# A factorisation-machine tower on one core: the first-layer weights' loads, GpSimd's gather schedule, the place of the sums and ScalarE's banks in the first group

### What does this kernel compute?

```python
# B=1024 rows, F=39 features, D=16, M=128
e = stack([tbl_f[ids[:, f]] for f in range(39)], axis=1)      # (B, 39, 16)
x0 = xk = e
for W in (f0, f1, f2):                  # (39*39,128), (128*39,128), (128*39,128)
    z   = einsum('bfd,bgd->bfgd', x0, xk).reshape(b, f * g, d)
    cur = einsum('bpd,pm->bmd', z, W)                          # (B, 128, 16)
    outs.append(cur); xk = cur
z = sum(concatenate(outs, axis=1), axis=-1)                    # (B, 384)
h = relu(concatenate([z, dense_ctx], 1) @ W_top1 + b_top1)
h = relu(h @ W_top2 + b_top2)
y = h @ W_top3
```

### What does the change do?

- w0 is read rotated from its own place for the first 20 features; only the parts that wrap around are copied to DRAM first, with 19 x 19 blocks in place of whole matrices.
- The small tables' loads are shared half and half by SyncE's and ScalarE's queues, and the second half of w1 is no longer held until x0 is gathered.
- VectorE prepares the first weights ahead of its last pick, and spreads w1's low parts otherwise.
- GpSimd issues 15 of group 1's gathers in the head (18 before) and the other 24 ahead of the sums of tiles 1 to 7 (21 ahead of those of 1 to 6 before). The counts for group 2 come out as before.
- For layer 0 of the quads 1 to 4, `sum_x1` follows `x1_low` directly, two slots sooner.
- ScalarE takes four banks (15 features) of a tile in the first group (three, 12 features, before), VectorE 24 (27 before), and GpSimd's sum has 17 slabs (14 before).

```diff
+WRAP = F - ROT + 1
-ACT_BANKS, FIRST_ACT_BANKS = (1, 4, 6, 9), (1, 4, 7)
+ACT_BANKS, FIRST_ACT_BANKS = (1, 4, 6, 9), (1, 4, 6, 9)
+LOW_AT = {0: range(0, 3), 2: (3, 4), 3: (5,), 4: (6,), 5: (7,), 6: (8, 9)}
-THIRD_LAST, THIRD_PER_TILE = 8, 2
+EARLY_TILES = TILES - GATHER_FROM
+SECOND, THIRD = (15, 15, 19, 22, 26, 29, 33, 36, 39), (12, 16, 19, 23, 26, 29, 33, 36, 39)
...
-            load_small(sp, range(0, n_small, 3))
-            sp.dma_start(w0_cols[:, 0:F, :], src).then_inc(w0_in, 16)
-            sp.dma_start(w0_cols[:, F:F + ROT - 1, :], src[:, 0:ROT - 1, :]).then_inc(w0_in, 16)
...
+            load_small(sp, range(0, n_small, 2))
+            def rotated(flat, first, features, row, step, dst):
+
                 for r in range(RPC):
                     n = len(range(r, ROT, RPC))
                     rows = bass.AP(tensor=flat.tensor, offset=flat.offset + r * step * M,
...
+                                   ap=[[row * M, features], [RPC * step * M, n], [1, M]])
+                    sp.dma_start(dst[F * r + first:F * r + first + features, 0:n, :], rows).then_inc(v_in, 16)
+
+            src, n = w0.rearrange("(f g) m -> f g m", g=F), F - WRAP
+            sp.dma_start(w0_cols[:, 0:n, :], src[WRAP:F, WRAP:F, :]).then_inc(w0_in, 16)
+            sp.dma_start(w0_cols[:, n:2 * n, :], src[WRAP:F, 0:n, :]).then_inc(w0_in, 16)
...
+            rotated(w0, 0, WRAP, F + 1, 1, va)
+            rotated(w0, 0, WRAP, F + 1, F, vb)
+            sp.wait_ge(w0_in, 16 * 4)
+            rotated(w0_cols.rearrange("f g m -> (f g) m"), WRAP, n, 2 * n + 1, 1, va)
+            rotated(w0_rows.rearrange("f g m -> (f g) m"), WRAP, n, n + 1, n, vb)
...
-                if k:
-
-                    x0_is_gathered(sp, 0)
...
+            x0_is_gathered(sp, 0)
             sp.wait_ge(zeroed, 3)
...
+                if g == 1 or g == 2:
+                    done = SECOND if g == 1 else THIRD
+                    return done[0] * n // EARLY_TILES if n <= EARLY_TILES else done[n - EARLY_TILES]
...
-                    if i < (THIRD_LAST if j == 1 else GATHER_LAST) and j + 1 < GROUPS:
+                    if i < (len(SECOND) - 1 if j < 2 else GATHER_LAST) and j + 1 < GROUPS:
...
-            load_small(act, [i for i in range(n_small) if i % 3])
+            load_small(act, range(1, n_small, 2))
...
-                    x1_low(due(j, s, X1L_AT)[0])
-                if due(j, s, S0_AT):
+                    n = due(j, s, X1L_AT)[0]
+                    x1_low(n)
+                    if is_whole(n):
+
+                        sum_x1(n)
+                if due(j, s, S0_AT) and not is_whole(due(j, s, S0_AT)[0]):
...
             for n in range(PICKS):
                 pick_rows(n)
...
+                if n == PICKS - 2:
+                    first_weights()
+            first_weights_low()
+            w1_low(LOW_AT[0])
...
-                if c == 2:
-                    w1_low(W1_PARTS[1][:2])
-            w1_low(W1_PARTS[1][2:])
+                if c > 0 and c in LOW_AT:
+                    w1_low(LOW_AT[c])
```

More of the change, by code:

```diff
@@ L226, in build @@
         onehot_t = onehot_t[0:SMALL_ROWS]
-        w0_cols = nc.dram_tensor("w0_cols", (F, F + ROT - 1, M), FP32).ap()
-        w0_rows = nc.dram_tensor("w0_rows", ((F + ROT - 1) * F, M), FP32).ap()
+        w0_cols = nc.dram_tensor("w0_cols", (F - WRAP, 2 * (F - WRAP), M), FP32).ap()
+        w0_rows = nc.dram_tensor("w0_rows", (2 * (F - WRAP), F - WRAP, M), FP32).ap()
         x0_rows = nc.dram_tensor("x0_rows", (P, D, FX), FP32).ap()
@@ L407, in _ @@
             sp.dma_start(ident[:], c_ident).then_inc(ident_in, 16)
-            load_small(sp, range(0, n_small, 3))
-            src = w0.rearrange("(f g) m -> f g m", g=F)
-            sp.dma_start(w0_cols[:, 0:F, :], src).then_inc(w0_in, 16)
-            sp.dma_start(w0_cols[:, F:F + ROT - 1, :], src[:, 0:ROT - 1, :]).then_inc(w0_in, 16)
[L414 to L418, removed]
+            load_small(sp, range(0, n_small, 2))
+            def rotated(flat, first, features, row, step, dst):
                 for r in range(RPC):
@@ L421, in _ @@
                     rows = bass.AP(tensor=flat.tensor, offset=flat.offset + r * step * M,
-                                   ap=[[row * M, F], [RPC * step * M, n], [1, M]])
-                    sp.dma_start(dst[F * r:F * (r + 1), 0:n, :], rows).then_inc(v_in, 16)
+                                   ap=[[row * M, features], [RPC * step * M, n], [1, M]])
[3 more added lines that the diff above has]
+            sp.dma_start(w0_cols[:, n:2 * n, :], src[WRAP:F, 0:n, :]).then_inc(w0_in, 16)
+            sp.dma_start(w0_rows[0:n, :, :], src[WRAP:F, WRAP:F, :]).then_inc(w0_in, 16)
+            sp.dma_start(w0_rows[n:2 * n, :, :], src[0:n, WRAP:F, :]).then_inc(w0_in, 16)
+            rotated(w0, 0, WRAP, F + 1, 1, va)
[3 more added lines that the diff above has]
+            rotated(w0_rows.rearrange("f g m -> (f g) m"), WRAP, n, n + 1, n, vb)
             sp.dma_start(ids_all[:, 1:GROUPS, :], ids[P:B, :].rearrange("(j p) f -> p j f", p=P)).then_inc(ids_in, 16)
             for k, banks in enumerate(W1_PARTS):
-                if k:
-                    x0_is_gathered(sp, 0)
                 fs = slice(FPB * banks[0], min(F, FPB * (banks[-1] + 1)))
@@ L995, in w1_low, with first_weights, first_weights_low @@
                     dve.tensor_tensor(w1_lo[:, cols], w1_stage[:, cols], w1_hi[:, cols].bitcast(FP32), ALU.subtract).then_inc(w1_lo_ready, 1)
+            def first_weights():
+                dve.wait_ge(v_in, 16 * 4 * RPC)
+                for c in range(CHUNKS):
+                    dve.tensor_tensor(vs[0:rows_of(c), c, :], va[0:rows_of(c), c, :], vb[0:rows_of(c), c, :], ALU.add).then_inc(v_prep, 1)
+                dve.wait_ge(v_prep, CHUNKS)
+                dve.tensor_scalar(vs[0:F, 0, :], vs[0:F, 0, :], 0.5, None, ALU.mult).then_inc(v_prep, 1)
+                dve.wait_ge(v_prep, CHUNKS + 1)
+                dve.nop().then_inc(v_prep, 1)
+            def first_weights_low():
+                dve.wait_ge(v_hi_ready, 1)
+                for c in range(CHUNKS):
+                    last = dve.tensor_tensor(v_lo[0:rows_of(c), c, :], vs[0:rows_of(c), c, :],
+                                             v_hi[0:rows_of(c), c, :].bitcast(FP32), ALU.subtract)
+                last.then_inc(v_lo_ready, 1)
             for n in range(PICKS):
                 pick_rows(n)
[L1000 to L1012, removed]
+                if n == PICKS - 2:
+                    first_weights()
+            first_weights_low()
+            w1_low(LOW_AT[0])
             dve.wait_ge(xp_ready, 1)
```

### What does the profiler show before the change?

One profiled execution on the slowest core, in us unless ns is written; L12 is line 12 of the kernel. 1 busy time (PEld: TensorE's weight loads), 2 busy tenths in 40 slices (PEclk: granted clock), 3 DMA queues, 4 the chain that ended last, 5 costly groups with the idle time before them and its releaser, 6 DMA issues.

```text
span 1307.4 us, 22666 instructions
## 1 busy us (share of the span) xinstructions
PE 1261.9 (97%) x5999; PEld 1027.1 (79%) x5999; DVE 1154.5 (88%) x3681; ACT 783.5 (60%) x2415; POOL 966.8 (74%) x965
## 2 busy tenths in 40 slices
PE   3899999999999999999999999999999999999998
PEld 3666777788878888788887888878887888878886
DVE  6899999999899988899889998899989998899970
ACT  1445546675566755667556765667556675666543
POOL 7888678888788787877888787886888765555640
PEclk8899999999999999999999999999999999999999
DMA  6521325213121231203222132211312123120201
GB/s 189 141 60 38 77 71 137 53 26 91 50 61 38 57 81 43 58 25 85 55 58 53 25 89 54 61 45 36 90 41 60 37 61 75 39 57 22 35 1 17
DMA packets 105218, 78.28 MB, mean 60 GB/s; under 512 B 52358, under 2 KB 77904, under 8 KB 104980
## 3 DMA queue, kind: packets, MB, share of 16 engines
q1 hardware_dynamic: 94122, 73.52, 22.1%
q0 software_dynamic: 9408, 2.43, 2.1%
q10 hardware_dynamic: 1560, 0.90, 0.2%
HBM read 16.24 MB, written 4.94 MB: 16 GB/s over the span
## 4 chain that ended last, share of the span: by engine, by line
PE 90%; DVE 3%; POOL 2%; DMA 2%; issue 1%; ACT 1%; SPq 1%; POOLq 0%; DVEq 0%
PE u_ps L664 62%; PE x_ps L639 10%; PE post_ps L693 5%; PE post_ps L684 5%; PE post_ps L703 2%; PE x_ps L632 2%; DVE parts L1043 2%; PE post_ps L711 1%; PE post_ps L582 1%; POOL parts L394 1%; DMA w_rows<-L_rec_f 1%; POOL xg L516 1%; DMA p<-L_rec_f 1%; PE u_ps L684 1%; DVE x_rot L917 1%
## 5 line engine op out<-in xcount | busy, mean ns | idle before, releaser
L1043 DVE SCALAR_TENSOR_TENSOR parts<-u_ps,xp,parts 128x128 f32<-128x128 f32 x2864 | 793.6, 342 | 80.9 <-PE u_ps L664 73.7
L878 ACT ACTIVATE parts<-u_ps,xp 128x128 f32<-128x128 f32 x1872 | 537.9, 372 | 416.0 <-PE u_ps L664 403.7
L394 POOL TENSOR_TENSOR parts<-parts 128x1024 f32<-128x1024 f32 (+1 forms) x508 | 607.5, 1196 | 205.7 <-ACT parts L878 112.2
L664 PE MATMUL u_ps<-w_hi,x_hi 128*128 128x512 f32 (+1 forms) x1280 | 565.8, 442 | 2.2 <-DVE x_lo L927 1.1
L664 PE MATMUL u_ps<-w_hi,x_lo 128*128 128x512 f32 (+1 forms) x1280 | 497.0, 388 | 0.0
L664 PE MATMUL u_ps<-w_lo,x_hi 128*128 128x512 f32 (+1 forms) x1280 | 495.5, 387 | 0.0
L516 POOL DMA_INDIRECT xg<-tbl,ids_all x294 | 283.2, 963 | 84.1 <-issue 61.0
L664 PEld LDWEIGHTS u_ps<-w_hi,x_hi 128*128 128x128 f32 x1280 | 242.0, 189 | 59.5 <-DVE parts L1043 12.5
L664 PEld LDWEIGHTS u_ps<-w_hi,x_lo 128*128 128x128 f32 x1280 | 240.5, 188 | 49.5
L664 PEld LDWEIGHTS u_ps<-w_lo,x_hi 128*128 128x128 f32 x1280 | 242.6, 190 | 46.4 <-issue 6.7
L803 ACT ACTIVATE z_hi<-z_ps 117x512 fp32r<-117x512 f32 (+1 forms) x189 | 114.1, 604 | 40.8 <-DVE z_ps L917 39.3
(11 more groups left out here) (108 smaller groups left out, 669.7 us busy)
## 6 DMA issues: line engine op xcount, KB each, us to landing
x_rot<-xt SPq DMA_DIRECT2D x620, 78.0 KB
x2r<-x SPq DMA_DIRECT2D x256, 32.0 KB
xg<-tbl,ids_all POOLq DMA_INDIRECT x294
x_rows<-xp SPq DMA_DIRECT2D x8, 320.0 KB, 4.0
blk<-x_rows SPq DMA_DIRECT2D x128, 20.0 KB
wt_sb<-W_top SPq DMA_DIRECT2D x1, 768.0 KB
w_cols<-L_rec_f SPq DMA_DIRECT2D x1, 760.5 KB
w_rows<-L_rec_f SPq DMA_DIRECT2D x1, 760.5 KB
```

The costliest lines, as they stand in the source:

```text
L394: eng.tensor_tensor(s[:, to:to + count], s[:, to:to + count], s[:, of:of + count], ALU.add).then_inc(add_step, 1)
L664: last = pe.matmul(out, x1[:, q % 2, r * P:(r + 1) * P], w[:, cols], start=(k == 0), stop=(k == 2))
L878: act.activation(parts[:, i % 2, features_of(True, j, u) + k, :], u_ps[s % RING][:, k * M:(k + 1) * M], ACT.Copy, scale=xp[:, j % 2, i, f: ...
L1043: dve.scalar_tensor_tensor(acc, prod, x0, acc, ALU.mult, ALU.add).then_inc(dve_part, 1)
```

### How long did it take before?

| what | value |
| --- | --- |
| time, median of 3 | 1309.08 us (1308.36 to 1309.81) |
| the profiled execution's own time | 1309.23 us |
| its span | 1307.4 us |
| PE busy | 1261.9 us (97%) |
| DVE busy | 1154.5 us (88%) |
| POOL busy | 966.8 us (74%) |
| ACT busy | 783.5 us (60%) |
| 50 to 215 us: PE, DVE, ACT, POOL busy | 157.14, 155.52, 80.38, 127.36 of 165 |
| 215 to 370 us: PE, DVE, ACT, POOL busy | 154.16, 142.29, 100.76, 130.79 of 155 |
| 0 to 50 us: granted clock by 10 us | 1.00, 1.00, 0.73, 0.50, 0.92 |

### Did it help?

Change in run time: +2.7%.

The changed kernel takes 1344.39 us (1343.63 to 1344.87, five runs) beside 1309.08 us before: slower, ratio 1.027 with a 95% interval of 1.0256 to 1.0284. The profiled execution has a span of 1342.9 us, 35.5 us longer than before.

A forecast was written before the change was run, and what follows sets the result against it. Group 0 was taken as bound by GpSimd, later groups by TensorE, merely shifting. The head's 0.5 us and group 0's 1.5 to 2 made about 2.5 us less than 1309.08: 1306.5 us, range 1301 to 1311.

The forecast's parts named there:

- the head: Kernel start, up to x0's first permutation at 34.43, held by 24 gathers on GpSimd; claimed gain 0.5 us.
- sooner weights don't move them: In the head: GpSimd's 24 gathers hold x0's first permutation to nearly 34.43, so earlier weights give little, 0.5 us.
- GpSimd bounds group 0: Group 0: eight longer sums and 24 gathers on GpSimd end near 136, holding tile 9; gain 1.5 to 2 us.
- VectorE's relief: Group 0: VectorE loses three products a tile and stops being the limit; at most some 9 us to be had.

### Why was the prediction wrong?

The forecast was 1306.5 us, a small gain; the measured time is 1344.39 us, 35.3 us more than before.

**The step that failed: the head.** It was put at a gain of 0.5 us, on the ground that the path goes through x0's gathers and that "sooner weights don't move them". It took the weights to come sooner. They came 37 us later: VectorE added the rotated rows of w0 at 64.97 us in place of 28.1, and the first layer-1 matmul started at 88.51 in place of 50.18. The path then no longer goes through the gathers at all. It did not quite do so before either: the gathers had landed by 33.05 us, but the chain to ScalarE's permutation of x0 at 34.43 ran over the copies of w0, the rotated reads, the load of w1 behind them in SyncE's queue (23.14 to 31.70) and ScalarE's split of w1. So weights that come sooner could bring 1.4 us by that way, and weights that come later cost their whole delay.

**The main cause is the row count of the new transfers.** The copies and reads of the 19 wrapped features have an outer size of 19. The reads ran at 22 GB/s with a DMA share of 0.07, what one engine of sixteen can show, and the four copies ended one after another, about 7 us apart; the share before, with transfers of 39 rows and others beside them, was 0.95 from 20 to 30 us. In the trace a 19-row transfer raises its semaphore by two events, a 20-row one by eleven, and the reads of 39, 26 and 13 rows and the copies of 26 by fourteen. With 13 features read directly and 26 copied, one number changed and more bytes moved, the kernel took 1309.01 us: 35.4 us come back. With the loads of 20 and 19 rows alone put into the kernel before, and the rest of the change left out, it took 1343.32 us: 34.2 of the 35.3 us. The Trainium skill, page DMA: Bandwidth & Descriptors, section Why a DMA increments its semaphore by 16 and not by 1, says that a DMA runs on the largest number of engines, up to 16, that divides the outer sizes of both its access patterns. By that rule 39, 26 and 13 rows go on thirteen engines, 20 on ten and 19, a prime, on one. The trace agrees: its two, eleven and fourteen events are one more than these numbers each time.

**How it spread.** The four copies of 19 rows, sent between 9.67 and 14.2 us, ended at 44.97; the six direct reads of 20 rows issued behind them took 27.76 us to issue, where with 13 rows they took 2.65; those had landed by 43.5, so it is the copies for which the reads of 19 rows then waited. These took until 64.97, and the load of w1, next but one in SyncE's queue, was issued at 61.78 in place of 23.14. ScalarE splits w1 before it permutes x0; TensorE stood still for 54.8 us, until x0 was permuted at 73.8.

**Not the order of the work.** VectorE's wait for the weights was also moved ahead of its last pick, and GpSimd did wait 38.1 us behind that pick. With all picks put first again the kernel still took 1343.48 us, since ScalarE's permutation of x0 stands behind the high parts of w0 and w1 as well.

**The step that held in the main: GpSimd bounds group 0.** It was forecast that VectorE's relief would bring group 0 not 9 us but 1.5 to 2, since GpSimd's 24 gathers and eight sums of 17 slabs would hold a tile to near 136 us. With 13 and 26 rows in the loads, GpSimd worked without a hole from 102.12 to 136.9, a tile started on its sum at 136.93, and group 0 was 3.0 us shorter than before. That the 3.0 is near the forecast is partly luck: the first layer-1 matmul came 2.9 us later than before while GpSimd began its gathers for group 1 at the same time (40.72, and 40.59 before), so it had a longer lead, and how much of the 3.0 is that lead no run shows. In the changed kernel itself that tile started at 172.27, as far behind the first layer-1 matmul as here (83.8 us). With ScalarE at three banks as before, and 14 slabs in a sum, the kernel took 1305.68 us, 3.3 less than with four: the fourth bank, alone, is a loss in this group. What group 0 gained came with the rest of the change and that lead: with three banks it took 138.3 us, where the kernel before took 144.5.

**What stays open.** With 13 and 26 rows the head was still 2.9 us longer than before: x0's last gathers were issued by 30.28 and x0 was permuted at 36.90, against 34.43 before. w1's second half is no longer held until the gathers have landed and was in flight at that time; putting the hold back wasn't tried, so that this load is the reason is not shown. Nor is it shown what made the issue of the 20-row reads so slow.

### What carries over to other kernels?

Before a transfer is cut smaller, look at the outer size of each piece: here 19 rows cost 35 us where 26 with more bytes cost nothing. A stretch in which every engine waits and the DMA share stays near 1/16 (0.07 here) is worth a look for a transfer that runs on one DMA engine; the bytes alone, fewer here than before, pointed the other way. Ask also what stands behind a transfer in its queue: here it was the load of w1 that came 38.6 us late. When work moves from one engine to another, count the third engine that has to add up what moves: here three more slabs in GpSimd's sums cost more than three fewer products on VectorE brought, 3.3 us.

### What did the runs show that had not been expected?

- Transfers beside the one-engine ones were held even where they were not of that shape. With the new loads alone in the kernel before, a small table's load came 16.5 us late for TensorE and landed with the last 19-row copy (44.3 and 44.1 us). The issue of a 20-row read behind the copies took 4.6 us on average (27.76 for six), where that of a 13-row read behind 26-row copies took 0.44; no run has the one without the other, so that the copies held these is argued only.
- A late start gave part of itself back: with the loads alone changed, group 0 was 2.3 us shorter (142.2 us against 144.5). GpSimd started its gathers for group 1 there at 73.56, 13.9 us ahead of the first layer-1 matmul; before it was 9.6 us (40.59). That this is the reason is argued only; no run isolates it.
